# Stacks three deep, projections three batches ahead, steps written out, no matmuls on ones in the loop

## The edit

There are three sets of stacks instead of two. A batch is projected three batches ahead (its values still two), normalised four ahead; its parts are written at the end of one step and its stacks read in the next, after the maxima's rows of the step have been issued. The scratch tensor and the columns of wq and wk are laid out anew, so that a stack row's 8 heads lie side by side in DRAM, and both q stacks are read in full lines (288 columns instead of 256). The maxima's transpose is two of 32 columns instead of one of 64, so that its rows go out with another cut. The matmuls on ones go from the steps (13 a step) and 10 of 20 go before them. The steps are written out for all 8 batches; the increments that only kept two waits apart go. Some late tiles change place in SBUF.

```diff
+DEEP = 3
-        mp = sb("mp", [P, 2, 4 * H2], BF16)
-        mt = sb("mt", [2 * 4 * H2, P], BF16)
+        mp = sb("mp", [P, 2, 2, 2, H2], BF16)
+        mt = sb("mt", [4 * H2, S], BF16)
...
-            qst = [[attention.enter_context(nc.sbuf_tensor(f"qst{i}{eo}", [P, H2, S], BF16)) for eo in range(2)]
-                   for i in range(2)]
-            kst = [attention.enter_context(nc.sbuf_tensor(f"kst{i}", [P, H2, LINE], BF16)) for i in range(2)]
+            qst = [[attention.enter_context(nc.sbuf_tensor(f"qst{i}{eo}", [P, H2, LINE], BF16)) for eo in range(2)]
+                   for i in range(DEEP)]
+            kst = [attention.enter_context(nc.sbuf_tensor(f"kst{i}", [P, H2, LINE], BF16)) for i in range(DEEP)]
...
-        scr = nc.dram_tensor("stack_scratch", [B, P, TERMS, 2, LINE], BF16, kind="Internal").ap()
-        scr_rows = scr.rearrange("b (r h d) t k n -> b r k (d t) h n", r=2, h=H2)
+        scr = nc.dram_tensor("stack_scratch", [B, 2, TERMS, P, LINE], BF16, kind="Internal").ap()
...
-            def read_stacks(b, n):
-                sp.wait_ge(b_done, after(b_done, 8 * (b - 1)))
-                apart(sp)
-                for k, stack, written, cols in ((0, qst[n][0], q_written, slice(0, S)),
-                                                (1, kst[n], k_written, slice(0, LINE)),
-                                                (0, qst[n][1], q_written, slice(LINE - S, LINE))):
+                    dst = scr[b, k].rearrange("t p n -> p t n")
+                    sp.dma_start(dst[:, t0:t0 + n, :], src).then_inc((q_written, k_written)[k], 16)
+
+            def read_stacks(b):
+                n = b % DEEP
+                if b >= DEEP:
+                    sp.wait_ge(b_done, after(b_done, 8 * (b - DEEP + 1)))
+                for k, stack, written in ((0, qst[n][0], q_written), (1, kst[n], k_written),
+                                          (0, qst[n][1], q_written)):
                     sp.wait_ge(written, after(written, 48 * (b + 1)))
-                    apart(sp)
+                    rows_of = scr[b, k].rearrange("t (d h) n -> (t d) h n", h=NH)
                     for r in range(2):
-                        src = scr_rows[ds(b, 1), r, k, :, :, cols].rearrange("b r h n -> (b r) h n")
-                        sp.dma_start(stack[64 * r:64 * r + ROWS], src).then_inc(stack_ready, 16)
-
-            def write_mrow(b, n, hf):
+                        sp.dma_start(stack[64 * r:64 * r + ROWS], rows_of[:, H2 * r:H2 * r + H2, :]
+                                     ).then_inc(stack_ready, 16)
+
+            def write_mrow(b, hf):
                 sp.wait_ge(mt_ready, after(mt_ready, 2 * b + hf + 1))
-                apart(sp)
                 for par in range(2):
                     for part in range(2):
-                        r, at = 64 * par + ROWS + part, 32 * part + 16 * par
-                        sp.dma_start(qst[n][hf][r:r + 1].rearrange("o h (s q) -> o (h s) q", s=2),
-                                     mt[at:at + 16, :]).then_inc(mrow_ready, 16)
+                        r, at = 64 * par + ROWS + part, 16 * part + 8 * par
+                        sp.dma_start(qst[b % DEEP][hf][r:r + 1, :, 32 * hf:32 * hf + S], mt[at:at + 8, :]
+                                     ).then_inc(mrow_ready, 16)
...
             write_parts(0)
-            sp.wait_ge(ones_ready, after(ones_ready, 4))
-            read_stacks(0, 0)
+            sp.wait_ge(ones_ready, after(ones_ready, 2 * DEEP))
+            read_stacks(0)
             write_parts(1)
-            write_mrow(0, 0, 0)
-            read_stacks(1, 1)
+            write_mrow(0, 0)
+            read_stacks(1)
...
-            def step(b, n, norm, prep, ahead):
-                write_mrow(b, n, 1)
-                if ahead:
-                    write_mrow(b + 1, 1 - n, 0)
-                if prep:
-                    write_parts(b + 2)
-                    read_stacks(b + 2, n)
-                elif ahead:
+            def step(b):
+                write_mrow(b, 1)
+                if b == 0:
+                    write_parts(2)
+                elif b + 2 < B:
+                    read_stacks(b + 2)
+                if b + 1 < B:
+                    write_mrow(b + 1, 0)
+                if b == 0:
+                    read_stacks(2)
+                if b + 3 < B:
+                    write_parts(b + 3)
+                if b == B - 2:
                     load_late()
...
-                eo = g // 4
+                eo, n = g // 4, b % DEEP
...
-                pe.transpose(bank[0:64, 0:64].bitcast(BF16), mp[:].rearrange("p a c -> p (a c)"), idb[:]
-                             ).then_inc(mt_done, 1)
-
-            def probs_v(b, n, gp):
-
-
+                for sel in range(2):
+                    m = pe.transpose(bank[0:32, 64 * sel:64 * sel + 64].bitcast(BF16),
+                                     mp[:, sel].rearrange("p c a h -> p (c a h)"), idb[:])
+                m.then_inc(mt_done, 1)
...
             transpose_m(0, 0, w1b)
+            pe.wait_ge(v_ready, after(v_ready, 4))
+            transpose_x(2)
             for g in range(5, 8):
-                scores_a(0, 0, g)
-            pe.wait_ge(v_ready, after(v_ready, 4))
-            project_v(1, 1, 0)
-            project_v(1, 1, 1)
+                scores_a(0, g)
             pe.wait_ge(mt_ready, after(mt_ready, 1))
-            keep_busy(20)
-            scores_b(0, 0, 0)
-            scores_b(0, 0, 1)
-
-            def step(b, n, norm, prep, ahead):
+            project_qk(2)
+            pe.wait_ge(qk_ready, after(qk_ready, 12))
+            project_v(1, 0)
+            project_v(1, 1)
+            keep_busy(10)
+            scores_b(0, 0)
+            scores_b(0, 1)
...
                 a(0)
-                keep_busy(3)
                 a(1)
                 if prep:
                     pe.wait_ge(v_ready, after(v_ready, 4 * (b + 2)))
-                    transpose_x(b + 2)
+                    transpose_x(b + 3)
                 a(2)
...
                 if prep:
                     pe.wait_ge(att_ready, after(att_ready, b))
-                    project_qk(b + 2, n)
+                    project_qk(b + 3)
...
                 turn_sums(b, 0)
-                keep_busy(2)
                 a(4)
...
-                probs_v(b, n, 2)
-                scores_b(b, n, 6)
-                if prep:
-                    project_v(b + 2, n, 0)
+                probs_v(b, 2)
+                scores_b(b, 6)
+                if values:
+                    pe.wait_ge(v_ready, after(v_ready, 4 * (b + 2)))
+                    project_v(b + 2, 0)
                 a(5)
-                scores_b(b, n, 7)
-                if prep:
-                    project_v(b + 2, n, 1)
+                scores_b(b, 7)
+                if values:
+                    project_v(b + 2, 1)
...
                 a(7)
                 turn_sums(b, 1)
-                keep_busy(8)
                 gather_context(b)
...
-            steps(pe, step)
+            for b in range(B):
+                step(b)
...
+    by_dim = np.arange(D).reshape(NH, HD).T.reshape(D)
...
-        "wqkvp": np.concatenate([a["wq"], a["wk"], a["wv"], a["wproj"]], axis=1),
+        "wqkvp": np.concatenate([a["wq"][:, by_dim], a["wk"][:, by_dim], a["wv"], a["wproj"]], axis=1),
```

More of the change, by code:

```diff
@@ L147, in build @@
         comb = sb("comb", [P, GT, D])
-        h3t = sb("h3t", [P, NT * P])
         rt = [sb(f"rt{i}", [P, NT, E]) for i in range(5)]
@@ L152, in build @@
         sg = [sb(f"sg{i}", [P, GW]) for i in range(2)]
-        hh = [sb(f"hh{i}", [P, GW]) for i in range(E)]
         acc = sb("acc", [P, GT, D])
@@ L166, in build @@
         h3rest = sb("h3rest", [P, NT * P], F32R)
+        h3t = sb("h3t", [P, NT * P])
+        hh = [sb(f"hh{i}", [P, GW]) for i in range(E)]
         bk = [ctx.enter_context(nc.psum_tensor(f"bank{i}", [P, 512], F32)) for i in range(8)]
         psa, psb, (psv, pst), (w0b, w1b) = bk[0:2], bk[2:4], bk[4:6], bk[6:8]
-        scr = nc.dram_tensor("stack_scratch", [B, P, TERMS, 2, LINE], BF16, kind="Internal").ap()
-        scr_rows = scr.rearrange("b (r h d) t k n -> b r k (d t) h n", r=2, h=H2)
+        scr = nc.dram_tensor("stack_scratch", [B, 2, TERMS, P, LINE], BF16, kind="Internal").ap()
         waits_met = sem("waits_met")
@@ L248, in build, with group_normed @@
         block = ctx.enter_context(nc.Block())
[L250 to L263, removed]
+        def group_normed(b):
+            return b - (B - NG + 1) if b >= B - NG + 1 else None
         @block.sync
@@ L270, in write_parts @@
                 sp.wait_ge(parts_step, after(parts_step, 3 * (b + 1)))
-                apart(sp)
-                dst = scr[ds(b, 1)].rearrange("b p t k n -> (b p) t k n")
                 for t0, n, k, src in ((0, 3, 0, parts[:, 0:1, 0, :].broadcast_to([P, 3, LINE])),
@@ L278, in write_parts @@
                                       (5, 1, 1, parts[:, 0:1, 1, :])):
```

(216 more changed lines are left out.)

## The program it belongs to

```python
x = layernorm(hidden_states, ln1_g, ln1_b)
q, k, v = x @ wq + bq, x @ wk + bk, x @ wv + bv      # each split into 16 heads of 8
for i in range(0, S, 32):                            # windows of 64 tokens, 32 apart
    start, end = max(0, i - 16), min(S, i + 48)
    attn = softmax(einsum('bqd,bkd->bqk', q[:, start:end] * scale, k[:, start:end]))
    wo = attn @ v[:, start:end]
    ...                                              # neighbouring windows blended by a ramp
out = ctx @ wproj + bproj + residual
```

## The kernel as it stood

| | |
|---|---|
| median of 3 runs (lowest to highest) | 396.9 us (391.68 to 400.08) |
| the profiled execution | 393.26 us, span 391.5 us |
| mean granted TensorE clock | 0.80 |
| busy: TensorE, VectorE, ScalarE, GpSimd | 298.5, 226.1, 141.4, 78.1 us |
| DMA packets; bytes moved | 39057; 22.98 MB |
| chain that ended last, by engine | PE 38%, DVE 17%, DMA 16%, SPq 13%, issue 10%, ACT 3% |
| matmuls on ones (L355), whole kernel | 142, 28.5 us busy |

### Profiler output for the unedited kernel

How to read it: one execution, slowest core, us unless ns; L and a number is a source line. 1 busy time by engine, 2 the same in 40 slices (tenths; PEclk the granted TensorE clock), 3 DMA queues, 4 the chain that set the end, 5 groups by cost and what they waited for, 6 DMA issues and landing times.

```text
span 391.5 us, 10964 instructions
## 1 busy us (share of the span) xinstructions
PE 298.5 (76%) x4194; PEld 232.2 (59%) x4194; DVE 226.1 (58%) x632; ACT 141.4 (36%) x282; POOL 78.1 (20%) x116
## 2 busy tenths in 40 slices
PE   6363769848769958657576687689889798999993
PEld 4132646736547836536455576556558687878893
DVE  6453506617525426428227254256888689879886
ACT  2243034235314334415322413516544622742310
POOL 4343002203103104104002001003353002302020
PEclk9865587688855568959857856869989899999998
DMA  6019370470650650731812905100000000000000
GB/s 181 14 46 188 78 130 2 126 99 4 145 79 4 140 82 5 174 47 43 167 18 74 150 3 183 43 1 2 0 2 1 0 3 0 28 1 0 28 27 29
DMA packets 39057, 22.98 MB, mean 59 GB/s; under 512 B 4832, under 2 KB 37984, under 8 KB 39008
## 3 DMA queue, kind: packets, MB, share of 16 engines
q1 hardware_dynamic: 39008, 22.28, 27.1%
HBM read 13.88 MB, written 8.13 MB: 56 GB/s over the span
## 4 chain that ended last, share of the span: by engine, by line
PE 38%; DVE 17%; DMA 16%; SPq 13%; issue 10%; ACT 3%; POOL 1%; DVEq 0%; ACTq 0%; POOLq 0%
DMA qst<-stack_scratch 11%; SPq L279 5%; DMA stack_scratch<-parts 5%; SPq L299 5%; PE bank L400 5%; PE bank L658 5%; SPq L291 3%; DVE xh L1027 3%; PE bank L640 3%; PE bank L439 3%; DVE acc L1358 2%; PE bank L641 2%; PE bank L642 2%; PE bank L369 2%; PE bank L492 2%
## 5 line engine op out<-in xcount | busy, mean ns | idle before, releaser
L1068 DVE TENSOR_REDUCE nm<-bank 128x8 f32<-128x512 f32 x64 | 43.2, 688 | 71.1 <-PE bank L400 70.8
L400 PE MATMUL bank<-kst,qst 48*64 48x64 bf16 x1024 | 35.7, 226 | 43.2 <-DMA qst<-stack_scratch 30.8
L400 PEld LDWEIGHTS bank<-kst,qst 48*64 48x64 bf16 x1024 | 28.7, 136 | 57.4 <-issue 56.5
L875 POOL TENSOR_TENSOR rs<-ve,mhalf 128x2 f32<-128x2 f32 (+1 forms) x24 | 19.9, 828 | 169.7 <-DVE ve L1024 162.5
L741 ACT ACTIVATE prob<-bank 128x512 f32<-128x512 f32 x64 | 36.7, 601 | 31.6 <-PE bank L416 31.3
L658 PEld LDWEIGHTS bank<-wds,hh 128*128 128x128 f32 x256 | 32.3, 191 | 7.2 <-issue 5.6
L416 PE MATMUL bank<-qst,kst 50*64 50x64 bf16 x1024 | 29.6, 207 | 8.5 <-issue 4.7
L658 PE MATMUL bank<-wds,hh 128*128 128x128 f32 x256 | 33.7, 277 | 2.9 <-DVE acc L1358 2.4
L827 ACT ACTIVATE sg<-bank 128x512 f32<-128x512 f32 x32 | 19.0, 600 | 45.0 <-PE bank L642 45.0
L1358 DVE SCALAR_TENSOR_TENSOR acc<-bank,rt,acc 128x128 f32<-128x128 f32 x112 | 32.6, 340 | 1.1
L416 PEld LDWEIGHTS bank<-qst,kst 50*64 50x64 bf16 x1024 | 23.6, 120 | 13.8 <-issue 11.5
(11 more groups left out here) (140 smaller groups left out, 508.0 us busy)
## 6 DMA issues: line engine op xcount, KB each, us to landing
qst<-stack_scratch SPq DMA_DIRECT2D x32, 192.0 KB, 4.9
stack_scratch<-parts SPq DMA_DIRECT2D x16, 216.0 KB, 2.5
kst<-stack_scratch SPq DMA_DIRECT2D x16, 216.0 KB, 4.9
stack_scratch<-parts SPq DMA_DIRECT2D x16, 144.0 KB, 2.3
stack_scratch<-parts SPq DMA_DIRECT2D x16, 72.0 KB, 2.7
qst<-mt SPq DMA_DIRECT2D x64, 4.0 KB, 2.2
out_x<-fin SPq DMA_DIRECT2D x4, 256.0 KB, 2.3
xs<-in_x SPq DMA_DIRECT2D x1, 896.0 KB, 7.7
```

Of the source, the lines that this page charges most:

```text
L400: m = pe.matmul(psa[g % 2][WIN * half:WIN * half + WIN, WIN * h2:WIN * h2 + WIN], qst[n][eo][rows_, h2, at - 32 * eo:at - 32 * eo + WIN], ...
L1068: dve.tensor_reduce(nm[:, g, :], psa[g % 2][:].rearrange("p (h k) -> p h k", h=H2), AX_X, ALU.max, negate=True).then_inc(max_done, 1)
```

## On the chip

Run time went down by 10.2%.

The changed kernel took 355.38 us (median of 4 runs, 351.01 to 359.66) where the kernel before took 398.49 us beside it: a ratio of 0.8976, 95% interval 0.8768 to 0.9185. The profiled execution took 355.84 us (span 354.0) against 393.26 us (span 391.5), 37.5 us less in span.

The account below looks back on a forecast made before the run. The prediction took the kernel to be bound by a loop of waits, not an engine. Six steps at 21.3 us instead of 28.0, 6.7 less each, gave 396.9 - 40 = 357 us, range 342 to 374.

Parts of the forecast that it names:

- The wait for the stacks: Before each batch's scores: 10.7 us in two steps, 5.35 us a step, on the path and expected to go.
- The ones: The 13 matmuls on ones: 6.5 us in two steps, 3.25 a step, also go; part only fills other waits.
- a step comes to between 19.4 us (both gone) and 22.65: Step time forecast: 19.4 us without stacks' wait and ones, 22.65 without the stacks' wait alone; 21.3 taken.
- A step that projects nothing: The step that also loads nothing: 19.8 us from its scores to the next maxima's rows, showing the rest can run so.
- The rows that warned: Profile rows on the clock: TensorE busy 24.45 us a step with 0.56 granted, against 20.5 at 0.74.
- the way to slower: Clock falls to 0.5 without ones: 23.7 us work, 29.0 a step, 3 us more at start, 406 us; slower 0.05.
- new waits of 5.3 us a step for the maxima's rows: In the slower case, the old wait returns as 5.3 us waits for the maxima's rows, making 29.0 us a step.
- A gain of 6.7 us in each of six steps: The six steps that wait for stacks go from 28.0 to 21.3 us each, 40 us in all.
- the longer start: Before the steps: a third projection and fourth normalisation, about cancelled by the ones gone from the last two steps.
- the ones gone from the last two steps: In the last two steps: a saving expected to about cancel the longer start; no separate size given.

## Looking back

### Why the time fell, and what the prediction had right and wrong

The main cause is that the stacks are no longer waited for. In the kernel before TensorE stood idle 50.8 of the 187.1 us of its steps 1 to 7, in the changed one 16.8 of 153.2, with the same 136 us of busy time. With all of the change except the lead (the earlier projection and the third set of stacks, with some small things) the kernel took 380.3 us, and with the lead 357.2: 23.1 us of the 37 that the ratio of that comparison (0.9058) gives. The other 14 us came with the new layout and the written-out steps; with the ones left in place that part was 14 us too (ratio 0.9643). How those 14 us come about is open but for about 1.2 us a step on the way from the cut to the scores. And taking the ones out cost time: put back into the changed kernel they gave 341.25 us, 14 us less than the changed kernel's 355.4. With the ones kept throughout, the lead is worth 40 us (from 0.9643 to 0.8633 of the 396.5 us of the kernel before).

Point by point:

- **The wait for the stacks was put on the path, 5.35 us a step, and expected to vanish. Right.** The scores of two steps waited 11.7 us before, mostly for the stacks, and 1.0 us after, for VectorE's maxima. The reason given, three buffers and projections three batches ahead, was half right: the earlier projection does it without the third buffer. With two sets of stacks and the earlier projection the kernel took 356.97 us.
- **The ones were priced as up to 3.25 us a step that go with them. Wrong, in its sign.** The step of the argument that failed is "a step comes to between 19.4 us (both gone) and 22.65": the five steps after the first came to 23.4 us on the mean (116.9 us in all), above the whole span given. Without the ones the granted clock is 0.50 in the fourth to seventh of the eight steps, and the fourth and fifth take 22.4 to 22.6 us of TensorE; with the ones the clock is 0.84 to 0.85 in these two and they take 17.7 to 18.1. Taken out of the kernel before, they changed nothing (395.8 against 396.5 us), since there the slower TensorE used up part of its wait for the stacks, 14.1 us in five steps instead of 24.2.
- **A step that projects nothing was read as a sign that the rest can run in 19.8 us. Misread.** Those 19.8 us run from that step's scores to the next maxima's rows and are not a whole step. From output projection to output projection the same step took 23.9 us in the kernel before, and 19.7 in the changed one.
- **The rows that warned were read, and put on the wrong side.** The prediction quoted a step of 24.45 us of TensorE at 0.56 against 20.5 at 0.74, and kept it for the way to slower, with 0.50 and 23.7 us of work in a step. The work came out near that, 22.4 to 22.6 us. What did not come is the second half of that way, new waits of 5.3 us a step for the maxima's rows: over five steps of the changed kernel TensorE waited 1.0 us for them.
- **A gain of 6.7 us in each of six steps, 40 us in all, and nothing elsewhere.** By the two profiled executions the five steps gave 4.9 us each (28.3 to 23.4), 24.7 in all. The start with the first step gave 0.8, where 6.7 was put for that step and the longer start was to cancel with the ones gone from the last two steps. The last two steps gave 9.2 us and the part behind them 2.8. The sum is 37.5.
- **The layout and the written-out steps had no term.** On the kernel before they were worth 14 us. So the mechanism, stacks that are waited for, was right, and that the time came so close to 357 us (355.4 measured, inside 342 to 374) is in part luck, through terms that cancel: about 8 us credited for the ones (1.35 us in each of six steps) where their removal cost 14, the 14 us of the layout left out, and the gain of the first step put where the last two had it.

The Trainium skill's page "TensorE: Matmul & The Clock Gate", in "Part 1: The HAM clock gate", says that a gate passes TensorE's clock at half or at full rate according to how busy the engine has recently been. The rows agree on the two levels: 0.50 for four steps without the ones, and step means of 0.81 to 1.00, up to the higher level, with them. The profile's busy share does not tell which level is granted: the step at 0.50 has TensorE busy 22.59 of 23.78 us, the same step with the ones, at 0.84, 17.65 of 20.87.

### What to carry to other kernels

When a step waits for a round trip through DRAM, look in SyncE's rows and the chain for what releases the read: here it was the write of the same step, so starting the round trip a step earlier took the wait away, and more buffers did not. Removing idle time makes the next limit count: price the steps at the clock that the new schedule will be granted, by rows of the same work at both levels. Matmuls that only fill time are worth testing in both schedules, since here they were worth nothing beside a long wait and 14 us without it.

### What the runs showed that was not expected

- The changed kernel's steps run at the lower level (0.50) although TensorE's records fill 22.59 of 23.78 us. With 13 matmuls on ones more in each step (26.5 us busy in the whole kernel, some before the steps) the granted clock of steps 1 to 7 is 0.81 to 1.00 and these steps take 135.3 us instead of 153.2.
- The new layout cut the DMA packets from 39057 to 21902 while the bytes rose from 22.98 to 23.71 MB, and the reads landed hardly sooner: a median of 4.7 and 4.8 us from issue, against 4.9.
